# Local attention on eight cores: a new order of the calls of every engine, with the query projection between two transposes

## Chip, cores and metric

The kernel runs on the 8 cores of one Trainium2 chip; each core computes 512 of the 4096 tokens (2 batches of 2048), without any exchange between cores. The metric is the device time of the slowest core in microseconds.

## The reference

The input is x (2 x 2048 x 128), modulated by six vectors that come from a small product. The first half is a recurrent attention block with a gate and a feed-forward; the second half, which the change touches, is six layers of local attention with a feed-forward:

```python
for i in range(6):
    x = attn_layer(shift_tokens(x), Wqkv[i], q_scale[i], k_scale[i], Wo[i]) + x
    x = ffn_layer(shift_tokens(x), ln_g[i], ln_b[i], W1[i], b1[i], W2[i], b2[i]) + x
# attn_layer: 16 heads of 64; q, k, v = split(x @ Wqkv)
#   q, k = l2norm(q) * q_scale, l2norm(k) * k_scale, then rotary tables with a scale
#   attention of each window of 32 tokens to itself and to the window before, softmax(8 q k)
#   out @ Wo
# ffn_layer: layer norm, hg = x @ W1 + b1, then (a * gelu(gate)) @ W2 + b2 (inner width 341)
```

Everything is float32.

## The kernel before

The program is a row of blocks: modulation, norm and convolution, the recurrence, gate and feed-forward of the first half, and last `windowed_layers` (from about 810 us on). Each core holds a region of 768 tokens (its own 512 and 256 ahead of them that the windows reach back to), channels on partitions, in `xa` and `xb`.

`windowed_layers` cuts the region into tiles of 128 tokens. All tiles of the six layers are numbered through: N = 33 tiles j, 32 of which have queries (one has keys and values alone). The feed-forward is done in 17 parts of up to 256 tokens (two tiles); part p is woven into the iteration that follows its last tile. So an iteration is either a quiet one (a tile alone) or one with a feed-forward part. The first tiles of a layer may start while the last part of the layer before is still being worked on: `tokens` waits for the parts whose output it reads.

There is no planner. Each engine has one list of calls, written out by hand as the body of a loop over i, and every call waits on semaphores by itself; an engine executes its list in order. The calls for one tile j, with engine and line:

- POOL: `tokens` (L2018 to L2020) copies the tile with its halo into `xs`; `table` (L2029) makes the rotary table; `add_q` (L2035) and `add_k` (L2039) add the two rotary products; `probabilities` (L2045) multiplies the exponentials by the reciprocal sums.
- PE: `queries`, `keys`, `values` (all L2061, four matmul rows of 512 each) project; `turn_q` and `turn_k` (L2086, eight transposes each) turn queries and keys; `similar` (L2111) makes q k for two halves; `turn_p` (L2123) turns the probabilities, half 1 first; `outputs` (L2136) multiplies by the values; `mixed` (L2146) is the output projection. Feed-forward: `ff_sum` (L2154), `ff_in` 0 to 2 (L2165), `ff_out` (L2173).
- ACT: `squares` (L2206) of the projected queries (k = 0) or keys (k = 1); `norms` (L2211 to L2213) the reciprocal norms of both; `turned_q` (L2221) and `turned_k` (L2233) move transposes from PSUM to SBUF; `key_halo` (L2227); `values` (L2240); `softmax` (L2247, exponentials); `turned_p` (L2255); `outputs` (L2264); feed-forward calls from L2273 to L2309, among them two table loads (L2298, L2309).
- DVE: `query_parts` and `key_parts` (L2342 to L2344) make rotary products from PSUM; `query_norm` and `key_norm` (L2360, both helper `normed`) multiply by the reciprocal norms; `square_sums` (L2383); `masked` (L2389); `from_maximum` (L2398, L2399); `sums` (L2406, L2407); `add_output` (L2414); feed-forward: `ff_center` (L2420), `ff_normed` (L2426), `ff_hidden` 0 to 2 (L2432), `ff_residual` (L2439).
- SP: the DMAs that shift the values by a window (L1994, L1996), and the weights of the next layer.

PSUM banks are shared by fixed numbers: queries and keys of a projection use banks 0 and 1, so `queries` of tile j waits until `key_parts` of tile j - 1 has read them, and `keys` of tile j until `query_parts` of j has; the values and the transposed queries use banks 4 and 5, so `turn_q` waits until the values have been copied.

The order of PE's calls in the loop of before, for i (the feed-forward calls only where a part is woven in): `queries(i+2)`, `ff_sum 0`, `turn_q(i+1)`, `turn_k(i+1)`, `ff_sum 1`, `similar(i+1, 0)`, `turn_p(i, 1)`, `similar(i+1, 1)`, `ff_in 0`, `turn_p(i, 0)`, `keys(i+2)`, `ff_in 1`, `outputs(i)`, `ff_in 2`, `values(i+1)`, `ff_out`, `mixed(i)`.

Of the kernel before, what the change touches and what calls it, by code (L numbers as in the profile page):

```python
# [8 lines left out]
ALU = mybir.AluOpType  # L9
ACT = mybir.ActivationFunctionType  # L10
AX_X = mybir.AxisListType.X
# [3 lines left out]
P = 128  # L15
# [7 lines left out]
DH = 64  # L23
PAIRS = HEADS // 2
# [33 lines left out]
FIRST = LEAD - DEPTH * REACH  # L58
# [1844 lines left out]
def windowed_layers(nc, s, out):  # L1903
# [6 lines left out]
    a, ps, mod, xa = s.a, s.ps, s.mod, s.xa  # L1910
# [7 lines left out]
    N = BASE[DEPTH]  # L1918
# [3 lines left out]
    before = lambda j: sum(ATTENDS[:max(j, 0)])  # L1922
# [11 lines left out]
    with ExitStack() as c:  # L1934
        def sb(name, shape):
            return sbuf(nc, c, name, shape)
# [4 lines left out]
        tabs, masks, xb, vs, qt, kt, pt, biases = s.tabs, s.masks, s.xb, s.vs, s.qt, s.kt, s.pt, s.biases  # L1941
# [10 lines left out]
        s1 = sb("s1", [P, 2, PAIRS, 2 * WIN])  # L1952
        mx = sb("mx", [P, 2, PAIRS])
# [13 lines left out]
        QK0, FF0, S0, O0 = 0, 2, 4, 6  # L1967
        HALF = [slice(64 * e, 64 * e + 64) for e in range(2)]
# [6 lines left out]

        ssq_to = lambda j, k: before(j + 1) + j + 1 if k else before(j + 1) + max(j, 0)

        def tile(step, j, *more):
            if 0 <= j < N:
                step(j, *more)  # L1980

        def ff(step, i, *more):
            if i in WOVEN:
                step(WOVEN[i], *more)

        with nc.Block() as block:
# [20 lines left out]
            @block.gpsimd  # L2007
            def _(pool):
                own = Link(pool, q["pool"])

                def tokens(j):


                    l, t = PLACE[j]
                    past(pool, "xa_ready", sum(1 for m, lo, _, _ in PARTS if m < l and (m < l - 1 or lo < (t + 1) * TILE)))
                    past(pool, "v_mm", j - 1)
                    x = xs[:, j % 2]
                    own(pool.tensor_copy(x[0:64], xa[0:64, t * TILE + 1:(t + 1) * TILE + 1 + HALO]))  # L2018
                    own(pool.tensor_copy(x[64:128], xa[64:128, t * TILE:(t + 1) * TILE + HALO]))
                    pool.tensor_tensor(x[64:128, HALO:HALO + 1], x[64:128, HALO:HALO + 1], cols[64:128, t:t + 1],  # L2020
                                       ALU.mult).then_inc(q["xs"], 1)
                    pool.wait_ge(q["xs"], j + 1)

                def table(j):
                    l, t = PLACE[j]
                    if j == BASE[l]:
                        pool.wait_ge(s.attn_w_in[l % 2], (l // 2 + 1) * 48)
                    past(pool, "k_parts", j - 1)
                    pool.tensor_tensor(tab[:, j % 2].unsqueeze(1), tabs[:, t:t + 1, :], scales[:, l % 2].unsqueeze(1),  # L2029
                                       ALU.mult).then_inc(q["tab"], 1)  # L2030

                def add_q(j):
                    if ATTENDS[j]:
                        pool.wait_ge(q["q_parts"], before(j) + 1)
                        pool.tensor_tensor(qr[:], qr[:], t2[:], ALU.add).then_inc(q["q_added"], 1)  # L2035

                def add_k(j):
                    pool.wait_ge(q["k_parts"], j + 1)
                    pool.tensor_tensor(kr[:], kr[:], t3[:], ALU.add).then_inc(q["k_added"], 1)  # L2039

                def probabilities(j):
                    if ATTENDS[j]:
                        pool.wait_ge(q["sums"], before(j) + 1)
                        prh = pr[:].rearrange("p m f j -> p (m f) j")
                        pool.tensor_tensor(prh, prh, rs[:].unsqueeze(2).broadcast_to([P, 2 * PAIRS, 64]), ALU.mult)\  # L2045
                            .then_inc(q["p_ready"], 1)

                pool.wait_ge(s.tabs_in, 32)
                for i in range(-1, N + 2):
                    tile(add_q, i - 1)  # L2050
                    tile(tokens, i)
                    tile(add_k, i - 1)
                    tile(probabilities, i - 2)
                    tile(table, i + 1)

            @block.tensor
            def _(pe):
# [66 lines left out]
                                           pr[:, m, :, :].rearrange("p f j -> p (f j)"), s.ident)  # L2124
                    ins.then_inc(q["pt_mm"], 1)

                def outputs(j):
                    if not ATTENDS[j]:
                        return
                    pe.wait_ge(q["pt_in"], 4 * before(j) + 4)  # L2130
                    pe.wait_ge(q["v_in"], j + 1)
                    pe.wait_ge(q["v_shifted"], 32 * j + 16)
                    for k in range(2):
                        for m in range(PAIRS):
                            for e in range(2):
                                ins = pe.matmul(ps[HALF[e], O0 + k, 64 * m:64 * m + 64],  # L2136
                                                vs[:, j % 2, 1 - k, DH * (2 * m + e):DH * (2 * m + e) + DH],
                                                pt[:, m, 2 * k + e].rearrange("p f i -> p (f i)"), start=True, stop=True)
                        ins.then_inc(q["o_mm"], 1)

                def mixed(j):
                    if not ATTENDS[j]:
# [31 lines left out]
                                        stop=(j == NCH - 1))  # L2174
                    ins.then_inc(q["w2_mm"], 1)

                for i in range(-2, N + 1):
                    tile(queries, i + 2)
                    ff(ff_sum, i, 0)
                    tile(turn_q, i + 1)  # L2180
                    tile(turn_k, i + 1)
                    ff(ff_sum, i, 1)
                    tile(similar, i + 1, 0)
                    tile(turn_p, i, 1)
                    tile(similar, i + 1, 1)
                    ff(ff_in, i, 0)
                    tile(turn_p, i, 0)
                    tile(keys, i + 2)
                    ff(ff_in, i, 1)
                    tile(outputs, i)  # L2190
                    ff(ff_in, i, 2)
                    tile(values, i + 1)
                    ff(ff_out, i)
                    tile(mixed, i)

            @block.scalar
            def _(act):
                own = Link(act, q["act"])
# [110 lines left out]
                        act.preload_act_table_set(LN_EXP)  # L2309

                act.preload_act_table_set(LN_EXP)
                for i in range(-2, N + 1):
                    tile(softmax, i, 1)
                    ff(ff_values, i)
                    tile(squares, i + 2, 0)
                    ff(ff_squares, i)
                    tile(turned_q, i + 1)
                    tile(turned_k, i + 1)
                    ff(ff_rstd, i)
                    ff(ff_shift, i)  # L2320
                    tile(turned_p, i, 1)
                    ff(ff_gelu, i, 0)
                    tile(turned_p, i, 0)
                    ff(ff_gelu, i, 1)
                    tile(squares, i + 2, 1)
                    tile(outputs, i, 0)
                    ff(ff_gelu, i, 2)
                    tile(outputs, i, 1)
                    tile(values, i + 1)
                    tile(softmax, i + 1, 0)  # L2330
                    tile(norms, i + 2)
                    tile(key_halo, i + 2)

            @block.vector
            def _(dve):
                own = Link(dve, q["dve"])
# [53 lines left out]
                                          masks[:, PLACE[j][1], f, :].unsqueeze(1).broadcast_to([P, PAIRS, 64]), ALU.add)\  # L2390
                           .then_inc(q["s1_in"], 1)

                def from_maximum(j):
                    if not ATTENDS[j]:
                        return
                    for f in range(2):
                        dve.wait_ge(q["s1_in"], 2 * before(j) + f + 1)
                        own(dve.tensor_reduce(mx[:, f, :], s1[:, f], AX_X, ALU.max))  # L2398
                        dve.tensor_tensor(s1[:, f], s1[:, f], mx[:, f, :].unsqueeze(2).broadcast_to([P, PAIRS, 64]),  # L2399
                                          ALU.subtract).then_inc(q["smax"], 1)  # L2400

                def sums(j):
                    if ATTENDS[j]:
# [37 lines left out]
                       .then_inc(q["xa_ready"], 1)  # L2441

                dve.wait_ge(s.tabs_in, 32)
                for i in range(-2, N + 2):
                    tile(add_output, i - 1)
                    tile(query_norm, i + 1)
                    ff(ff_center, i)
                    tile(key_norm, i + 1)
                    tile(sums, i)
                    tile(query_parts, i + 2)  # L2450
                    ff(ff_normed, i)
                    tile(square_sums, i + 2, 0)
                    tile(masked, i + 1, 0)
                    tile(masked, i + 1, 1)
                    ff(ff_hidden, i, 0)
                    tile(from_maximum, i + 1)
                    ff(ff_hidden, i, 1)
                    tile(key_parts, i + 2)
                    ff(ff_hidden, i, 2)
                    tile(square_sums, i + 2, 1)  # L2460
                    ff(ff_residual, i)

                for b in range(2):
# [91 lines left out]
```

## Time and profile before

| what | value |
|---|---|
| median of 3 runs | 1538.46 us (1537.98 to 1540.59) |
| the profiled execution | 1530.04 us |
| its span on the slowest core | 1528.2 us (cores: 1517.8 to 1528.2) |
| mean granted TensorE clock of the cores | 0.857 to 0.866 |
| busy: PE, DVE, ACT, POOL | 1200.3, 1161.8, 907.2, 706.1 us |
| chain that ended last, by engine | PE 27%, ACT 10%, issue 5%, DVE 4%, POOL 1% |

Busy time is the sum of the spans of an engine's instructions. PE is TensorE, DVE is VectorE, ACT is ScalarE, POOL is GpSimd, SP is SyncE. The granted clock is given as a share of 2.4 GHz, so 0.5 is 1.2 GHz. A line of the timeline has the start from the beginning of the span, the duration, engine, line and operation, the tiles, and in brackets how long the engine had stood idle and what released it. Neighbouring instructions of one line are merged (x4: four of them).

### The profile page before, as it was taken

What the parts mean: (1) busy time and instruction counts of PE and PEld (TensorE: products, weight loads), DVE (VectorE), ACT (ScalarE), POOL (GpSimd) and SP (SyncE); (2) the same over time, 40 slices, a digit from 0 to 9 for tenths busy, and PEclk for the clock granted to TensorE, in tenths of its full rate; (3) what the DMA queues carried; (4) which work ended last, traced back from release to release, by engine and by line L of the source; (5) the groups of instructions that cost most, each with busy time, mean ns of one, the idle gap of its engine ahead of it and who ended that gap; (6) DMA issues with size and microseconds to landing.
All of it is one profiled execution on the core that took longest, in us unless ns stands there. A gap on an engine that the chain in (4) does not pass through costs nothing. (4 is left out here: it accounts for less than half of the span.)

```text
span 1528.2 us, 54246 instructions; the slowest of 8 cores (1517.8 to 1528.2 us)
## 1 busy us (share of the span) xinstructions
PE 1200.3 (79%) x22822; PEld 889.1 (58%) x22822; DVE 1161.8 (76%) x2979; ACT 907.2 (59%) x1849; POOL 706.1 (46%) x687
## 2 busy tenths in 40 slices
PE   4145788888888889897775788888788888888885
PEld 2034666666666677776542566666466565666663
DVE  5578989999899888663354888887778888888861
ACT  4245555555566666463242577777667777777762
POOL 0326666676667776664113444333433344333420
PEclk9566878777698989798876999999999999999996
DMA  2200000000000000000032011210120031211100
GB/s 55 62 1 2 4 3 4 4 4 4 3 4 4 4 4 5 3 5 4 4 104 73 26 29 29 74 57 29 57 74 20 24 102 29 90 40 29 29 15 21
DMA packets 23363, 43.17 MB, mean 28 GB/s; under 512 B 4849, under 2 KB 15537, under 8 KB 22354
## 3 DMA queue, kind: packets, MB, share of 16 engines
q1 hardware_dynamic: 23122, 39.71, 8.9%
q8 instruction: 181, 2.97, 0.8%
q14 instruction: 60, 0.49, 0.1%
HBM read 22.27 MB, written 0.26 MB: 15 GB/s over the span
## 5 line engine op out<-in xcount | busy, mean ns | idle before, releaser
L2061 PE MATMUL ps<-layer_wqkv,xs 128*128 128x512 f32 x392 | 194.3, 620 | 15.2 <-POOL xs L2020 5.8
L1460 DVE TENSOR_TENSOR_SCAN ps<-small_consts,ps 128x64 f32<-128x64 f32 x512 | 150.0, 293 | 22.9 <-DVE rc_resets L1414 0.9
L547 POOL TENSOR_TENSOR rc_state_decayed<-rc_state,rc_p 128x256 f32<-128x256 f32 x128 | 91.2, 713 | 89.9 <-DVE rc_state L1475 88.8
L2111 PE MATMUL ps<-kt,qt 128*64 128x64 f32 x2048 | 84.4, 244 | 56.4 <-ACT kt L2233 56.4
L2045 POOL TENSOR_TENSOR pr<-pr,rs 128x1024 f32<-128x1024 f32 x32 | 60.9, 1902 | 141.7 <-DVE rs L2407 141.7
L2018 POOL COPY xs<-xa 64x160 f32<-64x160 f32 x33 | 10.2, 309 | 241.9 <-PE ps L2061 184.2
L1447 DVE TENSOR_TENSOR ps<-rc_thresholds,ps 128x60 f32<-128x60 f32 x512 | 113.0, 221 | 10.5
L2111 PEld LDWEIGHTS ps<-kt,qt 128*64 128x64 f32 x2048 | 76.1, 156 | 71.3 <-issue 71.3
L2061 PEld LDWEIGHTS ps<-layer_wqkv,xs 128*128 128x128 f32 x392 | 70.4, 197 | 72.0 <-issue 69.6
L2255 ACT ACTIVATE pt<-ps 64x512 f32<-64x512 f32 x128 | 75.5, 590 | 60.5 <-PE ps L2123 58.6
L789 PE MATMUL ps<-rc_ux,rc_kd_rows 32*64 32x128 f32 x1024 | 67.7, 334 | 30.5 <-DVE rc_ux L1469 28.4
L2206 ACT ACTIVATE squares<-ps 128x1024 f32<-128x1024 f32 x65 | 66.4, 1022 | 40.8 <-PE ps L2061 40.6
L2039 POOL TENSOR_TENSOR kr<-kr,k_parts 128x1024 f32<-128x1024 f32 x33 | 77.8, 2359 | 14.9 <-DVE k_parts L2344 12.4
L2035 POOL TENSOR_TENSOR qr<-qr,q_parts 128x1024 f32<-128x1024 f32 x32 | 77.3, 2416 | 14.6 <-DVE q_parts L2344 14.6
L2383 DVE TENSOR_REDUCE rn<-squares 128x16 f32<-128x1024 f32 x65 | 78.5, 1207 | 0.0
L2221 ACT ACTIVATE qt<-ps 64x1024 f32<-64x1024 f32 x64 | 65.2, 1019 | 20.8 <-PE ps L2086 19.3
L1475 DVE TENSOR_TENSOR rc_state<-rc_state_decayed,ps 128x256 f32<-128x256 f32 x128 | 53.0, 414 | 31.5 <-PE ps L789 30.1
L2136 PEld LDWEIGHTS ps<-pt,vs 128*64 128x64 f32 x2048 | 63.6, 140 | 18.9 <-ACT pt L2255 13.5
L2360 DVE TENSOR_TENSOR qr<-qr,rn 128x1024 f32<-128x1024 f32 x32 | 66.9, 2090 | 9.1 <-ACT rn L2213 9.1
L2136 PE MATMUL ps<-pt,vs 128*64 128x64 f32 x2048 | 68.0, 226 | 1.7 <-ACT pt L2255 1.7
L746 PE MATMUL ps<-conv_out,rc_w 128*128 128x128 f32 x304 | 58.8, 341 | 12.8 <-ACT rc_k_raw L1225 12.7
L1469 DVE TENSOR_TENSOR rc_ux<-ps,small_consts 128x128 f32<-128x128 f32 x128 | 36.4, 285 | 42.4 <-PE ps L780 41.8
(320 smaller groups left out, 3511.5 us busy)
## 6 DMA issues: line engine op xcount, KB each, us to landing
vs<-vs SPq DMA_DIRECT2D x33, 384.0 KB, 3.5
layer_wqkv<-in_wqkv SPq DMA_DIRECT2D x6, 1536.0 KB, 8.8
vs<-vs SPq DMA_DIRECT2D x32, 128.0 KB, 3.4
layer_wo_pairs<-in_wo SPq DMA_DIRECT2D x6, 512.0 KB, 9.2
layer_w<-in_w SPq DMA_DIRECT2D x6, 341.0 KB, 7.7
layer_w<-in_w SPq DMA_DIRECT2D x6, 192.0 KB, 6.5
x_stream<-in_x SPq DMA_DIRECT2D x4, 256.0 KB, 7.4
gate_wff<-in_L_attn_Wff SPq DMA_DIRECT2D x3, 256.0 KB, 3.6
```

The source lines that it names most:

```text
L547: return pool.tensor_tensor(out, x, y, ALU.mult)
L789: ins = pe.matmul(ps[HALF[k // 2], DS + k % 2, 0:2 * DK], kdx[QUAD[k], par, t, :], ux[QUAD[k]].rearrange("p m v -> p (m v)"), start=True, ...
L1447: dve.tensor_tensor(at_link(k)[:, :, :, 1:], of_block, at_link(k)[:, :, :, 0:1].broadcast_to([P, 2, 2, NTH]), ALU.is_gt).then_inc(q["above ...
L1460: dve.tensor_tensor_scan(links[:, to:to + SCAN], s.ratios, links[:, link(k):link(k) + SCAN], 0.0, ALU.mult, ALU.add).then_inc(q["resets"], 1)
L2035: pool.tensor_tensor(qr[:], qr[:], t2[:], ALU.add).then_inc(q["q_added"], 1)
L2039: pool.tensor_tensor(kr[:], kr[:], t3[:], ALU.add).then_inc(q["k_added"], 1)
L2061: ins = pe.matmul(ps[:, bank0 + m, :], xs[:, j % 2, HALO:HALO + TILE], wqkv[:, l % 2, col + 512 * m:col + 512 * m + 512], start=True, stop ...
L2111: ins = pe.matmul(ps[HALF[k], S0 + f, 64 * m:64 * m + 64], qt[:, m, n, :], kt[:, m, WIN * n:WIN * n + 2 * WIN], start=True, stop=True)
L2136: ins = pe.matmul(ps[HALF[e], O0 + k, 64 * m:64 * m + 64], vs[:, j % 2, 1 - k, DH * (2 * m + e):DH * (2 * m + e) + DH], pt[:, m, 2 * k + e ...
L2255: act.activation(pt[HALF[f], 4 * h:4 * h + 4, :, f, :].rearrange("p m n i -> p (m n) i"), ps[HALF[f], O0 + h, :].rearrange("p (n i) -> p n ...
L2360: return dve.tensor_tensor(heads(dst[:]), heads(dst[:]), rn[:, norm:norm + HEADS].unsqueeze(2).broadcast_to([P, HEADS, DH]), ALU.mult)
L2383: dve.tensor_reduce(dst, heads(sq[:, k, :]), AX_X, ALU.add).then_inc(q["ssq"], 1)
```

## The change

It changes the sequence of the calls in the loop bodies of POOL, PE, ACT and DVE, and widens the bounds of all these loops to the same pair (a call outside 0 to N - 1 does nothing). `outputs` on PE and `from_maximum` on DVE are split into their two halves, so that a feed-forward call can stand between them. No instruction is added or removed, and all waits stay with their calls.

```diff
+        FIRST, LAST = -5, N + 4
...
@@ POOL
-                for i in range(-1, N + 2):
-                    tile(add_q, i - 1)
-                    tile(tokens, i)
-                    tile(add_k, i - 1)
+                for i in range(FIRST, LAST):
                     tile(probabilities, i - 2)
                     tile(table, i + 1)
+                    tile(add_q, i)
+                    tile(tokens, i + 1)
+                    tile(add_k, i)
@@ PE
-                for i in range(-2, N + 1):
+                for i in range(FIRST, LAST):
+                    tile(turn_q, i + 1)
+                    ff(ff_sum, i, 0)
                     tile(queries, i + 2)
-                    ff(ff_sum, i, 0)
-                    tile(turn_q, i + 1)
                     tile(turn_k, i + 1)
                     ff(ff_sum, i, 1)
...
                     ff(ff_in, i, 1)
-                    tile(outputs, i)
+                    tile(outputs, i, 0)
                     ff(ff_in, i, 2)
+                    tile(outputs, i, 1)
                     tile(values, i + 1)
@@ ACT
-                for i in range(-2, N + 1):
+                for i in range(FIRST, LAST):
+                    ff(ff_shift, i - 1)
+                    tile(turned_p, i - 1, 1)
+                    ff(ff_gelu, i - 1, 0)
+                    tile(turned_p, i - 1, 0)
+                    ff(ff_gelu, i - 1, 1)
+                    tile(squares, i + 1, 1)
+                    tile(outputs, i - 1, 0)
+                    ff(ff_gelu, i - 1, 2)
+                    tile(outputs, i - 1, 1)
+                    tile(norms, i + 1)
+                    tile(softmax, i, 0)
                     tile(softmax, i, 1)
+                    tile(values, i)
+                    tile(key_halo, i + 1)
                     ff(ff_values, i)
+                    tile(turned_q, i + 1)
+                    ff(ff_squares, i)
                     tile(squares, i + 2, 0)
-                    ff(ff_squares, i)
-                    tile(turned_q, i + 1)
                     tile(turned_k, i + 1)
                     ff(ff_rstd, i)
-                    ff(ff_shift, i)
-                    tile(turned_p, i, 1)
-                    ff(ff_gelu, i, 0)
-                    tile(turned_p, i, 0)
-                    ff(ff_gelu, i, 1)
-                    tile(squares, i + 2, 1)
-                    tile(outputs, i, 0)
-                    ff(ff_gelu, i, 2)
-                    tile(outputs, i, 1)
-                    tile(values, i + 1)
-                    tile(softmax, i + 1, 0)
-                    tile(norms, i + 2)
-                    tile(key_halo, i + 2)
@@ DVE
-                for i in range(-2, N + 2):
+                for i in range(FIRST, LAST):
                     tile(add_output, i - 1)
-                    tile(query_norm, i + 1)
                     ff(ff_center, i)
                     tile(key_norm, i + 1)
                     tile(sums, i)
...
                     tile(square_sums, i + 2, 0)
                     tile(masked, i + 1, 0)
                     tile(masked, i + 1, 1)
+                    tile(from_maximum, i + 1, 0)
                     ff(ff_hidden, i, 0)
-                    tile(from_maximum, i + 1)
+                    tile(from_maximum, i + 1, 1)
                     ff(ff_hidden, i, 1)
+                    tile(square_sums, i + 2, 1)
+                    ff(ff_hidden, i, 2)
                     tile(key_parts, i + 2)
-                    ff(ff_hidden, i, 2)
-                    tile(square_sums, i + 2, 1)
+                    tile(query_norm, i + 2)
                     ff(ff_residual, i)
```

## Rows read from the trace of the kernel before

**Rows 1.** Windows: busy us of each engine, granted clock, DMA share, GB/s.
```profile
830.00:1500.00 670.00, 558.19 (x6055) 407.15 (x6056) 539.37 (x700) 474.27 (x757) 258.30 (x219) 0.96 0.15 44
```

**Rows 2.** Waits, 830 to 1500 us: total us, times, longest us.
```profile
...
POOL xs L2018 <- DVE xa L2439: 57.7, 6, 9.7
PE ps L2111 <- ACT kt L2233: 56.4, 32, 2.2
...
```

**Rows 3.** Timeline of an iteration without feed-forward, from `keys` on.
```profile
996.35 2.05 PE L2061 MATMUL ps<-layer_wqkv,xs 128*128 128x512 f32 x4
...
998.49 1.02 ACT L2206 ACTIVATE squares<-ps 128x1024 f32<-128x1024 f32 x1 [0.63 <-PE ps L2061]
999.55 1.23 DVE L2342 TENSOR_TENSOR kr<-ps,tab 128x1024 f32<-128x1024 f32 x1 [0.59 <-ACT squares L2206]
...
1002.46 0.31 POOL L2018 COPY xs<-xa 64x160 f32<-64x160 f32 x1 [7.70 <-PE ps L2061]
...
1003.50 2.36 POOL L2039 TENSOR_TENSOR kr<-kr,k_parts 128x1024 f32<-128x1024 f32 x1
1003.80 0.31 ACT L2211 ACTIVATE rn<-rn,norm_biases 128x32 f32<-128x32 f32 x1
...
1004.85 2.09 DVE L2360 TENSOR_TENSOR qr<-qr,rn 128x1024 f32<-128x1024 f32 x1 [0.42 <-ACT rn L2213]
```

**Rows 4.** Timeline of an iteration with feed-forward and what follows it.
```profile
970.92 1.15 PE L2111 MATMUL ps<-kt,qt 128*64 128x64 f32 x32 [1.04 <-ACT kt L2233]
...
973.67 1.13 PE L2165 MATMUL ps<-ff_values,layer_w 128*128 128x256 f32 x4
...
975.07 1.88 PE L2061 MATMUL ps<-layer_wqkv,xs 128*128 128x512 f32 x4
...
980.70 1.88 PE L2061 MATMUL ps<-layer_wqkv,xs 128*128 128x512 f32 x4
...
985.50 1.88 PE L2061 MATMUL ps<-layer_wqkv,xs 128*128 128x512 f32 x4
...
987.35 1.06 PE L2086 MATMUL ps<-small_consts,qr 128*128 128x128 f32 x8
...
988.48 1.06 PE L2086 MATMUL ps<-small_consts,kr 128*128 128x128 f32 x8
988.51 2.06 ACT L2221 ACTIVATE qt<-ps 64x1024 f32<-64x1024 f32 x2
...
990.59 1.02 ACT L2233 ACTIVATE kt<-ps 128x1024 f32<-128x1024 f32 x1
...
991.76 1.15 PE L2111 MATMUL ps<-kt,qt 128*64 128x64 f32 x32 [2.22 <-ACT kt L2233]
```

**Rows 5.** Timeline: `keys` of three more iterations.
```profile
955.93 1.88 PE L2061 MATMUL ps<-layer_wqkv,xs 128*128 128x512 f32 x4
...
1154.12 1.88 PE L2061 MATMUL ps<-layer_wqkv,xs 128*128 128x512 f32 x4
...
1195.06 1.88 PE L2061 MATMUL ps<-layer_wqkv,xs 128*128 128x512 f32 x4
```

**Rows 6.** Windows and timeline: the granted clock, and `similar` in it.
```profile
952.00:954.00 2.00, 2.00 (x29) 1.60 (x25) 1.17 (x2) 0.54 (x1) 2.00 (x1) 0.58 0.05 8
...
953.30 1.98 PE L2111 MATMUL ps<-kt,qt 128*64 128x64 f32 x32
```

**Rows 7.** Timeline: DVE and POOL instructions that overlap.
```profile
971.59 0.74 POOL L2029 TENSOR_TENSOR tab<-rotary_tables,layer_qk_scales 128x256 f32<-128x256 f32 x1
...
1081.27 2.58 DVE L2360 TENSOR_TENSOR qr<-qr,rn 128x1024 f32<-128x1024 f32 x1
...
1082.73 1.72 POOL L2029 TENSOR_TENSOR tab<-rotary_tables,layer_qk_scales 128x256 f32<-128x256 f32 x1
...
1183.81 2.36 POOL L2039 TENSOR_TENSOR kr<-kr,k_parts 128x1024 f32<-128x1024 f32 x1
...
1184.22 3.04 DVE L2360 TENSOR_TENSOR qr<-qr,rn 128x1024 f32<-128x1024 f32 x1
```

More of the change, by code:

```diff
@@ L2125, in turn_p, with outputs @@
                     ins.then_inc(q["pt_mm"], 1)
-                def outputs(j):
+                def outputs(j, k):
                     if not ATTENDS[j]:
                         return
[L2130 to L2139, printed above, removed]
+                    if k == 0:
+                        pe.wait_ge(q["pt_in"], 4 * before(j) + 4)
+                        pe.wait_ge(q["v_in"], j + 1)
+                        pe.wait_ge(q["v_shifted"], 32 * j + 16)
+                    for m in range(PAIRS):
+                        for e in range(2):
+                            ins = pe.matmul(ps[HALF[e], O0 + k, 64 * m:64 * m + 64],
+                                            vs[:, j % 2, 1 - k, DH * (2 * m + e):DH * (2 * m + e) + DH],
+                                            pt[:, m, 2 * k + e].rearrange("p f i -> p (f i)"), start=True, stop=True)
+                    ins.then_inc(q["o_mm"], 1)
                 def mixed(j):
@@ L2391, in masked, with from_maximum @@
                            .then_inc(q["s1_in"], 1)
-                def from_maximum(j):
+                def from_maximum(j, f):
                     if not ATTENDS[j]:
                         return
[L2396 to L2400, printed above, removed]
+                    dve.wait_ge(q["s1_in"], 2 * before(j) + f + 1)
+                    own(dve.tensor_reduce(mx[:, f, :], s1[:, f], AX_X, ALU.max))
+                    dve.tensor_tensor(s1[:, f], s1[:, f], mx[:, f, :].unsqueeze(2).broadcast_to([P, PAIRS, 64]),
+                                      ALU.subtract).then_inc(q["smax"], 1)
                 def sums(j):
```

## The prediction

> **What bounds the kernel now.** I read the stretches first. The change touches only the last stage, local attention with its feed-forward; it runs from 830 to 1500 us, and in those 670 us PE is busy 558, DVE 539, ACT 474, POOL 258 [rows 1]. No engine is full, so the period of a tile comes from a loop that passes through several engines. The waits name two of its places: PE waits 56.4 us in 32 waits, 1.8 each, for the transposed keys before `similar`, and POOL waits six times for the feed-forward of the layer before [rows 2].
>
> Then the order of time, counted from the start K of a tile's `keys` on PE. After an iteration without feed-forward [rows 3], K = 996.35: squares end at K+3.2, `key_parts` starts there, `square_sums` follows, then (after `values` and a softmax on ACT) `norms` at K+7.5, and `query_norm` runs from K+8.5 to K+10.6. That `query_norm` needs 2.09 us, where 1.1 to 1.2 would do without `add_k`, on POOL from K+7.15 (it ends 1.09 after that, as below). In a feed-forward iteration [rows 4] PE has no gap from `keys` at 975.07 through `values`, `queries` at 985.50, the query transposes at 987.35 and the key transposes at 988.48; then ACT moves the queries (2.06 us) and the keys (1.02), and PE stands 2.22 us before `similar` at 991.76.
>
> The starts of `keys` two apart give the period of a pair (one tile with feed-forward, one without): 955.93 to 996.35 is 40.4 us, 1154.12 to 1195.06 is 40.9; in the second the next layer's tokens wait for the residual [rows 3, 5].
>
> **The clock.** Behind the long PE gap the granted clock falls to the lower of its levels, 1.2 GHz: 952 to 954 us shows 0.58, and 32 `similar` matmuls take 1.98 us there against 1.15 at 2.4 GHz [rows 4, 6]. With the transposes of P around them, `similar` to `keys` takes 4.59 us in the slowed tile (991.76 to 996.35); in the warm feed-forward tile it takes 4.15 (970.92 to 975.07), about 3.1 without the `ff_in` of 1.13 inside it [rows 3, 4]. So a slowed tile costs some 1.4 us, and the slow `similar` rows are in about 8 of the 15 pairs.
>
> **The SBUF lock.** DVE's `query_norm` and POOL's adds exclude each other. One that starts 0.4 us after `add_k` takes 3.04 us and ends 1.09 after it. The other way round, `table` starts while `query_norm` runs and takes 1.72 us in place of 0.74 [rows 7]. Who is first keeps it.
>
> **The change part by part.** No instruction is added or removed, no DMA either. (1) SP is untouched; POOL's list is only rotated, with the same sequence add_q, tokens, add_k, probabilities, table: nothing. (2) The wider loop bounds add calls that do nothing: nothing. (3) DVE: `square_sums` of the keys goes ahead of `key_parts`, `query_norm` from the head of the next iteration to just behind `key_parts`. (4) ACT: `norms` goes ahead of softmax and `values`; `turned_q` ahead of the query squares. (5) PE: `queries` goes between the transposes; `outputs` is halved around the last `ff_in`. (6) `from_maximum` is halved around `ff_hidden` 0.
>
> After an iteration without feed-forward: squares end K+3.2, sums K+4.4, norms K+4.8 to 5.8, `key_parts` (2.3 us, three instructions) ends K+6.7. `query_norm` starts at once; tokens start K+6.1 and are done K+7.1, so `add_k` comes second, and `query_norm` has the lock: 1.2 us, done K+7.9, 2.7 earlier than before [rows 3]. `values` on ACT stands behind both softmaxes, to K+8.05; the query transposes need its bank, so they run K+8.2 to 9.3. What is late next is `add_k`: from K+7.9, held back 0.75, to K+10.3, so `key_norm` ends at K+11.9 with the feed-forward's centering before it. `queries` (behind `ff_sum`) run K+10.1 to 12.0, key transposes to 13.1. On ACT the query squares (1.02) now stand between `turned_q` (to K+11.5) and `turned_k`; they wait for `queries`: 12.1 to 13.1, `turned_k` to 14.3, `similar` at 14.45. `query_parts` waits for those squares as well, K+13.3 to 15.6, `probabilities` hides beside it. `keys` of the feed-forward tile come at K+18.65; before K+19.14 [rows 3, 4]. Gain 0.5.
>
> Then PE is the limit. `ff_in` 1 waits for `keys` and for `ff_hidden` 0 (the halved `from_maximum` costs nothing, as the keys cover it; without them 0.3). `ff_in` 2 now waits some 0.3 for `ff_hidden` 1, which both output halves covered. `values` come at K+24.9, before K+24.8: the first gain is used up. `query_norm` runs from K+27.5, its transposes as soon as `mixed` ends, K+29.9; `queries` to 32.8; key transposes 32.8 to 33.9, no earlier than before (K+32.55). But the queries were moved meanwhile: `turned_q` 31.1 to 33.2, squares to 34.2, `turned_k` to 35.2, `similar` at K+35.35 against K+35.83 [rows 4]. The PE gap before it is 1.5 us, not 2.2. With a warm clock the next `keys` come 3.2 later, K+38.6, against 40.4: 1.8 us gained of which 1.4 is the clock; DVE, at masks till K+39.2, sets nothing before `square_sums` at K'+3.2.
>
> In six pairs the tokens wait for `ff_residual`, which now stands behind `query_norm`. Tokens end K+30.3, hidden by the query transposes; `add_k` only at K+32.6, `key_norm` 33.9, `similar` 36.4, `keys` 39.6, against 40.9: 1.3 gained. The DMA that shifts V starts with `values`, 1.0 us later; it has over 10 us until `outputs`: nothing. Tiles not in pairs (some five steps) gain about 1 each.
>
> Sum: nine pairs at 1.8, six at 1.3, five single steps at 1.0: 29 us with a warm clock throughout. The clock is bounded by nothing gained (29 less 8 by 1.4 is 18) and all; a PE gap of 1.5 us is nearer to the 2.2 that goes slow half the time than to none, so I take half: 23, and 3 off for hand-overs that I set at 0.15 us: **20 us**. The profiled execution took 1530.04 us (span 1528.2), so 1510. The runs' median is 1538.46, 8.4 above it; 1538.46 less 20 is **1518.5**.
>
> **Rivals.** (a) *The lock goes to POOL.* In the feed-forward iteration `norms` end at K+27.45, behind a table load, and tokens at K+27.85: `query_norm` is first by 0.4 us. If `norms` are later by more than that, `add_k` takes the lock, `query_norm` ends at K+31.4 in place of 28.7, and now `queries`, too, stand behind it: transposes K+31.5, queries 34.4, squares 35.8, `turned_k` 36.8, `similar` K+37.0, 1.1 later than before. That can't be in the six iterations whose tokens wait for the residual; in the other 11 it is 12 us lost, against 8 won in the six: 4 us slower, 1543. If the quiet iterations lose the lock as well (margin 1.4 us), `similar` comes at K+16.5 there, not 15.0, another 22 us: 1565. For it: the margin, and that `query_norm` meets `add_k` in the rows of before. Against: `key_parts` itself releases `add_k`, and DVE is by then in the next call. The Trainium skill, "GPSIMD Engine Reference", section "Key points", states that GpSimd shares its SBUF interfaces with VectorE, with contention where a DVE instruction has two SBUF inputs; `query_norm` has two, so the rule speaks against putting it where `add_k` is released, and by it alone the result would be (a)'s 1543. By the rows it depends on who comes first.
> (b) *A wash.* The query squares in front of `turned_k` and the key sums in front of `key_parts` (1.0 and 1.2 us on the loop) eat all, and the clock stays: 15 pairs at 0 to 0.3, 1534 to 1539. For it: PE has no gap in half of the pair, and no work is removed.
> (c) *Everything warm.* 29 us and some of the later gaps: 1505 to 1509.
> That the order does not do what it says is no rival: every wait stays with its call, only the sequence differs.
>
> **How the numbers follow.** Forecast (15 to 24 us faster): 0.45. (c): 0.15. A smaller gain, 4 to 14 us, as half of a term fails: 0.12. (b): 0.10. (a): 0.18. Faster by over 0.2%, about 3 us and what a measurement of this kernel can tell: 0.45 + 0.15 + 0.12 = 0.72. Within it: 0.09. Slower: 0.18 of (a) and 0.01 of (b). The range leaves out the better part of (c) and the double price of (a): 1504 to 1545. The forecast's own range is 1514 to 1523.
>
> **What would show it.** Right: `query_norm` at 1.2 us, at once behind `key_parts`; `add_k` after it; PE's wait before `similar` near 1 to 1.5 us, and fewer 1.98 us `similar` rows; pairs of 38.6 to 39.6 us. Wrong: `query_norm` near 3 us and ending 1.1 after `add_k`; `queries` waiting behind it; PE waiting long for `norms`' chain; pairs of 40.5 or more.

## The result and the profile after

The kernel after takes 1513.26 us (median of 6 runs, 1509.2 to 1535.8) where the kernel before takes 1538.22 (6 runs beside it): ratio 0.984, 95% interval 0.9807 to 0.9872. The longest of the six executions, 1535.8 us, is one in which the cores of one die ran at a lower clock (0.82); the ratio leaves it out. The profiled execution took 1509.81 us, with a span of 1507.9 on its slowest core (cores 1492.0 to 1507.9).

The first answer is the waits of 830 to 1475 us on that core (core 2): total us, times, longest us.

```profile
POOL xs L2020 <- PE ps L2063: 162.0, 25, 12.9
...
POOL xs L2020 <- DVE xa L2441: 61.4, 6, 10.3
...
DVE kr L2363 <- POOL kr L2041: 37.5, 27, 2.4
PE ps L2113 <- ACT kt L2236: 34.4, 32, 1.3
...
PE ps L2088 <- DVE kr L2363: 23.6, 30, 1.9
```

All lines moved by two or three: L2113 is `similar`, L2363 the two norms, L2041 `add_k`, L2236 `turned_k`. PE's wait before `similar` went from 56.4 to 34.4 us [rows 2]. New is a wait of DVE's `key_norm` for `add_k`, 37.5 us in 27 times, which is the place where the change put the late work.

The windows of the stage show the same work of PE in fewer microseconds: 562.9 busy of 645, 87%, where it was 558.2 of 670, 83% [rows 1]. The mean granted clock is the same, 0.96.

```profile
830.00:1475.00 645.00, 562.91 (x6040) 405.36 (x6040) 510.29 (x700) 473.31 (x756) 284.96 (x220) 0.96 0.15 45
...
1463.00:1508.00 45.00, 26.10 (x143) 18.44 (x138) 6.23 (x14) 13.64 (x22) 1.90 (x1) 0.59 0.06 18
```

The timeline of one pair of tiles (start, duration, engine, operation; idle time and releaser in brackets), from `keys` on, answers to [rows 3, 4]:

```profile
953.53 1.88 PE L2063 MATMUL ps<-layer_wqkv,xs 128*128 128x512 f32 x4
...
959.53 0.68 DVE L2347 TENSOR_TENSOR k_parts<-ps,tab 128x512 f32<-128x512 f32 x1
960.13 1.21 DVE L2363 TENSOR_TENSOR qr<-qr,rn 128x1024 f32<-128x1024 f32 x1
960.25 1.15 POOL L2022 TENSOR_TENSOR xs<-xs,core_columns 64x1 f32<-64x1 f32 x1
961.48 2.36 POOL L2041 TENSOR_TENSOR kr<-kr,k_parts 128x1024 f32<-128x1024 f32 x1
961.49 1.06 PE L2088 MATMUL ps<-small_consts,qr 128*128 128x128 f32 x8 [0.36 <-DVE qr L2363]
...
963.01 1.88 PE L2063 MATMUL ps<-layer_wqkv,xs 128*128 128x512 f32 x4
...
967.65 1.15 PE L2113 MATMUL ps<-kt,qt 128*64 128x64 f32 x32 [0.83 <-ACT kt L2236]
...
971.80 1.88 PE L2063 MATMUL ps<-layer_wqkv,xs 128*128 128x512 f32 x4
...
980.32 1.23 DVE L2363 TENSOR_TENSOR qr<-qr,rn 128x1024 f32<-128x1024 f32 x1
980.45 1.27 POOL L2021 COPY xs<-xa 64x160 f32<-64x160 f32 x1
...
988.24 1.15 PE L2113 MATMUL ps<-kt,qt 128*64 128x64 f32 x32 [1.27 <-ACT kt L2236]
...
991.48 1.88 PE L2063 MATMUL ps<-layer_wqkv,xs 128*128 128x512 f32 x4
```

`query_norm` starts at once behind `key_parts` and takes 1.21 us (1.2 in all 31 tiles of this core after 840 us; before, 27 of the 31 took more than 1.5 us, and the mean of all was 2.09). `add_k` is second, `queries` stands between the transposes, and the gap before `similar` is 0.83 and 1.27 us, not 1.04 and 2.22 [rows 4]. The pair takes 37.95 us, against 40.4 before [rows 3, 5].

Where the 20.3 us between the two spans (1528.2 and 1507.9) lie: on these two cores, the first full step's `keys` come 2.1 us later (859.59, before 857.49); from there to the last projection (`values` of the last tile) it is 603.5 us in place of 629.1, 25.6 won; and the tail behind them takes 44.8 us in place of 41.6, with a granted clock of 0.59 in its window where 41 us at the end of before have 0.68. The stretch from the first full step's `keys` to the last projection is called the loop below. Over all eight cores the loop has a mean of 598.3 us, before 627.0: 28.7 us won. Of that 5.1 us are lost ahead of it, 3.1 of them before the first projection of the stage, where the change touches nothing (814.8 us in place of 811.7), and 2.1 us in the tail.

### The profile page after: what moved, and what is told of

Same layout as the page of the kernel before. It is cut to its first block and busy times, and to the rows that moved or that the text cites. A ratio compares the mean times of both kernels' runs of the same rounds, so it can differ in the third digit from the quotient of the medians.

```text
span 1507.9 us, 54246 instructions; the slowest of 8 cores (1492.0 to 1507.9 us)
## 1 busy us (share of the span) xinstructions
PE 1209.7 (80%) x22822; PEld 892.8 (59%) x22822; DVE 1134.1 (75%) x2979; ACT 906.5 (60%) x1849; POOL 730.7 (48%) x687
## 5 line engine op out<-in xcount | busy, mean ns | idle before, releaser
L2258 ACT ACTIVATE pt<-ps 64x512 f32<-64x512 f32 x128 | 75.6, 590 | 56.4 <-PE ps L2125 54.4
L2113 PE MATMUL ps<-kt,qt 128*64 128x64 f32 x2048 | 81.6, 239 | 34.4 <-ACT kt L2236 34.4
L2113 PEld LDWEIGHTS ps<-kt,qt 128*64 128x64 f32 x2048 | 73.6, 152 | 49.3 <-issue 49.3
L2386 DVE TENSOR_REDUCE rn<-squares 128x16 f32<-128x1024 f32 x65 | 78.9, 1214 | 18.0 <-ACT squares L2209 16.5
L2041 POOL TENSOR_TENSOR kr<-kr,k_parts 128x1024 f32<-128x1024 f32 x33 | 81.3, 2462 | 17.5 <-DVE k_parts L2347 15.2
L2224 ACT ACTIVATE qt<-ps 64x1024 f32<-64x1024 f32 x64 | 65.2, 1018 | 26.9 <-PE ps L2088 25.6
L2138 PE MATMUL ps<-pt,vs 128*64 128x64 f32 x2048 | 71.6, 227 | 1.7 <-ACT pt L2258 1.7
L2363 DVE TENSOR_TENSOR kr<-kr,rn 128x1024 f32<-128x1024 f32 x33 | 41.3, 1252 | 38.1 <-POOL kr L2041 37.5
L2148 PEld LDWEIGHTS ps<-ot,layer_wo_pairs 128*128 128x128 f32 x512 | 63.4, 196 | 9.1 <-issue 7.6
```

The source lines that it names most:

```text
L2113: ins = pe.matmul(ps[HALF[k], S0 + f, 64 * m:64 * m + 64], qt[:, m, n, :], kt[:, m, WIN * n:WIN * n + 2 * WIN], start=True, stop=True)
L2138: ins = pe.matmul(ps[HALF[e], O0 + k, 64 * m:64 * m + 64], vs[:, j % 2, 1 - k, DH * (2 * m + e):DH * (2 * m + e) + DH], pt[:, m, 2 * k + e ...
L2258: act.activation(pt[HALF[f], 4 * h:4 * h + 4, :, f, :].rearrange("p m n i -> p (m n) i"), ps[HALF[f], O0 + h, :].rearrange("p (n i) -> p n ...
L2363: return dve.tensor_tensor(heads(dst[:]), heads(dst[:]), rn[:, norm:norm + HEADS].unsqueeze(2).broadcast_to([P, HEADS, DH]), ALU.mult)
L2386: dve.tensor_reduce(dst, heads(sq[:, k, :]), AX_X, ALU.add).then_inc(q["ssq"], 1)
```

## The experiments

Each takes the kernel after and moves calls (the three with one engine's new list alone take the kernel before); none changes what is computed. Ratios are to the kernel before, with 95% intervals. A "slow" `query_norm` is one above 1.5 us.

**`norms` behind `values` and the first softmax on ACT.** It makes `norms` late, so that `add_k` comes first. `values` also goes ahead of both softmaxes, so the softmax is late too.

```diff
@@ ACT
                     tile(outputs, i - 1, 1)
+                    tile(values, i)
+                    tile(softmax, i, 0)
                     tile(norms, i + 1)
-                    tile(softmax, i, 0)
                     tile(softmax, i, 1)
-                    tile(values, i)
```

> The changed kernel with ACT's norms put back behind values and the first softmax. Theory (query_norm must reach the SBUF lock before add_k): norms then end about K+8.6 in quiet iterations and K+29.4 with feed-forward, after the tokens (K+7.1, K+27.9), so add_k takes the lock, most query_norm take 2 to 3 us and end 1.08 us after add_k; similar comes 1.5 to 2 us later in each iteration; 1540 to 1565 us, the whole gain gone. Rival (the gain comes from PE's order, query_norm's place in time does not matter): query_norm may be slow, but the time stays within 1510 to 1522.

Measured: 1588.59 us, 1.034 (1.0292 to 1.0389), above the expected range. `query_norm` is slow in 24 of 32 tiles. Waits of 830 to 1500 us, then the timeline of one tile:

```profile
PE ps L2088 <- DVE qr L2363: 76.0, 30, 5.8
...
DVE qr L2363 <- ACT rn L2216: 50.8, 28, 2.2
```

```profile
979.90 2.34 POOL L2041 TENSOR_TENSOR kr<-kr,k_parts 128x1024 f32<-128x1024 f32 x1
...
981.26 2.07 DVE L2363 TENSOR_TENSOR qr<-qr,rn 128x1024 f32<-128x1024 f32 x1 [1.66 <-ACT rn L2216]
...
983.48 1.06 PE L2088 MATMUL ps<-small_consts,qr 128*128 128x128 f32 x8 [2.96 <-DVE qr L2363]
```

`query_norm` ends 1.09 us after `add_k` (983.33 and 982.24), and now `queries` and the key transposes stand behind it. The direction is that of rival (a), the price is above it: 52 us over the kernel before beside it (1536.68), where I had 27 at its double. Only three of the eleven quiet steps between two steps with feed-forward are as worked out (`similar` at K+16.3 to K+16.6, forecast K+16.5); in the other eight it comes at K+17.4 to K+18.1. One of them, with `keys` at 1182.80:

```profile
1191.14 2.08 DVE L2363 TENSOR_TENSOR qr<-qr,rn 128x1024 f32<-128x1024 f32 x1 [1.66 <-ACT rn L2216]
...
1193.14 0.28 DVE L2416 TENSOR_TENSOR xb<-xa,ps 128x128 f32<-128x128 f32 x1
...
1195.86 0.42 DVE L2422 SCALAR_TENSOR_TENSOR ff_values<-ps,ff_values 128x256 f32<-128x256 f32 x1 [2.45 <-PE ps L2156]
1196.20 1.22 DVE L2363 TENSOR_TENSOR kr<-kr,rn 128x1024 f32<-128x1024 f32 x1
```

DVE's `add_output` (L2416) stands behind the slow norm, the sums of the feed-forward wait for it, and `ff_center` (L2422) waits for them ahead of `key_norm`. The prediction's price left this second path out. Nor are the steps whose tokens wait for the residual as worked out: they take 22.6 to 24.7 us, before 21.7 to 22.1, and (a) had counted them as 8 us won.

**`query_norm` at the head of the next iteration**, as before, the rest as after.

```diff
@@ DVE
                     tile(add_output, i - 1)
+                    tile(query_norm, i + 1)
...
-                    tile(query_norm, i + 2)
                     ff(ff_residual, i)
```

> The changed kernel with DVE's query_norm back at the head of the next iteration, behind add_output; all else as changed. Theory: add_k has the lock by then and add_output waits for mixed, query_norm ends near K+10.5 and K+31.5 in place of K+7.9 and K+28.7, and queries stand behind it on PE: 3 us or more lost in a pair, 1555 to 1570 us. Rival (PE's order alone): 1510 to 1522.

Measured: 1594.11 us, 1.0382 (1.0334 to 1.043), above the expected range; 27 slow, mean 2.33 us. So the new PE order without the early `query_norm` is worse than the old order.

**`queries` first on PE**, ACT as after.

```diff
@@ PE
+                    tile(queries, i + 2)
+                    ff(ff_sum, i, 0)
                     tile(turn_q, i + 1)
-                    ff(ff_sum, i, 0)
-                    tile(queries, i + 2)
                     tile(turn_k, i + 1)
```

> The changed kernel with PE's queries back ahead of the query transposes; ACT keeps turned_q ahead of the query squares. Theory: the query transposes come 1.9 us later, turned_q (2.06) and then the squares (1.02) stand in line before turned_k, similar 1 to 1.6 us later in each iteration, 1535 to 1550 us. Rival (DVE's early query_norm is all of the gain): 1510 to 1520.

Measured: 1581.16 us, 1.0293 (1.0245 to 1.034), above the expected range, with every `query_norm` at 1.2 us. Waits of 830 to 1500 us:

```profile
ACT qt L2224 <- PE ps L2088: 81.7, 30, 6.4
...
PE ps L2113 <- ACT kt L2236: 56.4, 30, 3.3
```

ACT stands at `turned_q` for transposes that now come behind `queries`, and the query squares stand behind that: the same 56.4 us before `similar` as before the change. `similar` runs at the lower clock in 19.3 tiles of a core, in the kernel after in 3.6. At 1.4 us each (below) that is 22 of the 64 us by which the loop is longer than after (662.7 and 598.3).

**`queries` first and the query squares ahead of `turned_q`**: both pairs in the old order, the early `query_norm` kept.

```diff
@@ PE, beside the edit above
@@ ACT
-                    tile(turned_q, i + 1)
-                    ff(ff_squares, i)
                     tile(squares, i + 2, 0)
+                    ff(ff_squares, i)
+                    tile(turned_q, i + 1)
```

> As the run with the queries first on PE, and ACT's query squares also back ahead of turned_q, so that only the place of the pair queries and squares is undone. Theory: behind an iteration with feed-forward similar comes at K+36.0 in place of K+35.35, after a quiet one no later: 0.65 us in each of 15 pairs, 1520 to 1527 us, with PE's wait before similar back at 2.2 us and the slower clock in some of the pairs. Rival (DVE's early query_norm is all): 1510 to 1516.

Measured: 1523.11 us, 0.9922 (0.9879 to 0.9965). With this pair undone about half of the gain is left: the early norm with the rest of the new order brings that half, and `queries` between the transposes, with ACT's order to match, the other. The loop is 612.1 us, between 627.0 and 598.3. A good part of the second half is the clock: `similar` is slow in 9.1 tiles of a core and not in 3.6, by 1.4 us each 8 of the 13.8 us.

**`ff_residual` ahead of `query_norm`.**

```diff
@@ DVE
-                    tile(query_norm, i + 2)
                     ff(ff_residual, i)
+                    tile(query_norm, i + 2)
```

> The changed kernel with two neighbouring DVE calls exchanged at the end of the body: ff_residual (0.48 us) stands in front of query_norm. Nothing else moves. Lock theory: residual waits for ff_out (K+28.1), so in the 11 iterations with feed-forward whose tokens do not wait for it add_k, ready at K+27.9, gets the lock first; query_norm takes about 3 us there and ends 2.6 us later, queries behind it; in the six others the tokens come 1 us earlier. 11 times 1.6 less 6 times 0.5: 1520 to 1532 us, and the slow query_norm number about 11. Rival (the lock costs little by itself, the order of the waits does it): half a microsecond at most in each, 1510 to 1518, query_norm at 1.2 us.

Measured: 1530.74 us, 1.0003 (0.9962 to 1.0044). The time is in the range, the reason only in part: 3 slow norms, not 11. One of them, with the residual in front:

```profile
984.64 2.37 POOL L2041 TENSOR_TENSOR kr<-kr,k_parts 128x1024 f32<-128x1024 f32 x1
984.80 0.49 DVE L2441 SCALAR_TENSOR_TENSOR xa<-ps,layer_vectors,xb 128x256 f32<-128x256 f32 x1 [0.99 <-PE ps L2175]
985.21 2.88 DVE L2363 TENSOR_TENSOR qr<-qr,rn 128x1024 f32<-128x1024 f32 x1
...
988.23 1.06 PE L2088 MATMUL ps<-small_consts,qr 128*128 128x128 f32 x8 [1.68 <-DVE qr L2363]
```

In the other feed-forward steps the norm keeps its 1.2 us but starts later, since the residual waits for `ff_out`. And the clock takes its part: `similar` runs at the lower clock in 10 to 12 tiles of each core, in the kernel after in 3.6. At 1.4 us each (below) that is 10 of the 18.4 us by which the loop is longer (616.7 and 598.3).

**DVE's new list alone, ACT's new list alone, PE's new list alone**, each in the kernel before.

> The kernel before with the new order on DVE alone (PE, ACT and POOL in the old one). Theory (the early query_norm pays only with norms ahead of softmax and values on ACT): the lock is lost as before, query_norm ends where it ended, the residual and the tokens behind it are later in the six iterations that wait for them: 1540 to 1560 us. Rival (DVE's order is the gain by itself): 1510 to 1525.

Measured: 1589.01 us, 1.0353 (1.0308 to 1.0398), 24 slow norms.

> The kernel before with the new order on ACT alone. Theory: norms come early, but DVE's key sums and query_norm stand where they stood, so nothing starts earlier, and the query squares now wait behind turned_q though queries are done first on PE: query_parts about 1 to 3 us later, 1545 to 1570 us. Rival (the early norms are the gain): 1515 to 1530.

Measured: 1607.79 us, 1.0473 (1.0423 to 1.0523), 27 slow norms, mean 2.34 us.

> The kernel before with PE's new list alone. Theory (the gain needs ACT, DVE and PE together): `query_norm` is as late as before (from K+8.5), the query transposes end at K+12, `queries` follow to K+14 and the key transposes stand behind them; ACT has the query squares ahead of `turned_q`, so nothing is moved before `queries` are done: `similar` comes 2 to 3 us later in every tile, 32 tiles by 2 to 3 us on the loop, 1590 to 1630 us. Rival: PE's order is what gains (the new place of `queries`), then 1515 to 1535.

Measured: 1704.46 us, 1.1086 (1.1057 to 1.1115). One quiet tile of it, whose `keys` start at 1048.24:

```profile
1058.82 1.94 PE L2088 MATMUL ps<-small_consts,qr 128*128 128x128 f32 x8 [2.97 <-DVE qr L2363]
...
1061.00 2.33 PE L2063 MATMUL ps<-layer_wqkv,xs 128*128 128x512 f32 x4
...
1063.44 1.02 ACT L2209 ACTIVATE squares<-ps 128x1024 f32<-128x1024 f32 x1 [5.43 <-PE ps L2063]
...
1064.71 2.05 ACT L2224 ACTIVATE qt<-ps 64x1024 f32<-64x1024 f32 x2
...
1067.94 1.35 PE L2113 MATMUL ps<-kt,qt 128*64 128x64 f32 x32 [2.59 <-ACT kt L2236]
```

The chain is the expected one: late norm, transposes, `queries`, squares, only then `turned_q`. `similar` comes at K+19.7 where it was at K+15.0 [rows 4, 5], 4.7 us later, not 2 to 3, and the granted clock of 830 to 1440 us falls to 0.87. Each of the three kernels is slower than its expected range. Against the kernel before beside it each list alone loses 54 to 168 us; together they win 25.

**`sums` ahead of `key_norm`, whole and in part.** In the first kernel the reduction and the reciprocal of the softmax sums both go to the head of DVE's list. The reciprocal releases POOL's `probabilities`, so POOL has a large add or product to run when `key_norm` comes. In the second only the reduction goes there.

```diff
@@ DVE: all of sums
                     tile(add_output, i - 1)
+                    tile(sums, i)
                     ff(ff_center, i)
                     tile(key_norm, i + 1)
-                    tile(sums, i)
@@ DVE: the reduction alone
                     tile(add_output, i - 1)
+                    tile(sums, i, 0)
                     ff(ff_center, i)
                     tile(key_norm, i + 1)
-                    tile(sums, i)
+                    tile(sums, i, 1)
```

> The changed kernel with DVE's sums ahead of ff_center and key_norm, into the 1.2 to 1.7 us in which DVE waits for add_k. Plain count of work: DVE has 1.2 us less to do behind key_norm, 1505 to 1512 us. Lock theory: with feed-forward the probabilities on POOL are then released before key_norm and follow add_k without a gap; they hold the lock for 1.9 us, key_norm ends 1.08 us after them, 1.6 us later than now: 1520 to 1540 us, key_norm at 2.5 to 3 us in about 17 tiles.

> The kernel after, but of `sums` only the reduction is moved ahead of the centering and `key_norm`; the reciprocal, which releases POOL's `probabilities`, stays behind `key_norm`. It is the control to sums_ahead. Lock theory: POOL stays quiet while `key_norm` runs, so `key_norm` takes 1.2 to 1.3 us in nearly all tiles; the reduction (0.6 to 1.1 us) lies in DVE's wait for `add_k`, and the time is that of the kernel after within 0.5%: 1508 to 1520 us. Rival: it was DVE's order itself that cost sums_ahead its 68 us (the key transposes stand behind the reduction on DVE); then most of that loss comes again, 1550 us or more with `key_norm` near 1.2.

Measured: 1581.32 us, 1.03 (1.0256 to 1.0343), 41 us above the expected range, and 1510.09 us, 0.9819 (0.9776 to 0.9863), inside it. The timeline of the first kernel, then of the second:

```profile
978.28 1.90 POOL L2047 TENSOR_TENSOR pr<-pr,rs 128x1024 f32<-128x1024 f32 x1
978.42 2.84 DVE L2363 TENSOR_TENSOR kr<-kr,rn 128x1024 f32<-128x1024 f32 x1 [0.30 <-POOL kr L2041]
```

```profile
967.40 1.23 DVE L2363 TENSOR_TENSOR kr<-kr,rn 128x1024 f32<-128x1024 f32 x1 [0.23 <-POOL kr L2041]
...
968.87 1.90 POOL L2047 TENSOR_TENSOR pr<-pr,rs 128x1024 f32<-128x1024 f32 x1 [1.57 <-DVE rs L2410]
```

In the first, `key_norm` ends 1.08 us after `probabilities` (981.26 and 980.18); 30 of 33 are slow. The two kernels differ in when a reciprocal of 0.25 us is issued, and by 71 us. So it is the lock that costs, not the reduction's place in DVE's list. The lock as a cause is shown here in a place that the change did not touch. The slow norms themselves are 30 times 1.5 us, 45 of the 77 us by which the loop is longer (673.7 and 596.5). Some ten more tiles of a core with `similar` at the lower clock are another 15; the rest is not worked out.

**The halves undone.**

```diff
@@ PE
                     ff(ff_in, i, 1)
                     tile(outputs, i, 0)
-                    ff(ff_in, i, 2)
                     tile(outputs, i, 1)
+                    ff(ff_in, i, 2)
@@ DVE
-                    tile(from_maximum, i + 1, 0)
                     ff(ff_hidden, i, 0)
+                    tile(from_maximum, i + 1, 0)
                     tile(from_maximum, i + 1, 1)
```

> The kernel after with `outputs` on PE in one piece behind `ff_in` 1 and `from_maximum` on DVE in one piece behind `ff_hidden` 0, as in the kernel before. Theory by the prediction's working: the halved `from_maximum` costs nothing and saves nothing, and whole outputs cover the wait of `ff_in` 2 for `ff_hidden` 1 that the halved ones left (0.3 us in 17 iterations): 1508 to 1516 us, no difference that can be measured or 1 to 5 us better. Rival: the halves are part of the gain (they let the softmax and the turn of P begin earlier), 0.5 to 1 us in each of 17 iterations lost: 1520 to 1532.

Measured: 1518.31 us, 0.9884 (0.9855 to 0.9912), between the two expectations; the intervals of this kernel and of the kernel after overlap, so that the halves gain at all is not shown by the time. Its trace has something more exact than its time. Three norms of the slowest core take 3.3 to 3.4 us. One of them:

```profile
1135.04 0.60 ACT L2267 ACTIVATE ot<-ps 128x512 f32<-128x512 f32 x1
...
1136.55 2.36 POOL L2041 TENSOR_TENSOR kr<-kr,k_parts 128x1024 f32<-128x1024 f32 x1 [0.37 <-DVE k_parts L2347]
1136.58 3.41 DVE L2363 TENSOR_TENSOR qr<-qr,rn 128x1024 f32<-128x1024 f32 x1 [0.18 <-ACT rn L2216]
...
1140.14 1.07 PE L2088 MATMUL ps<-small_consts,qr 128*128 128x128 f32 x8 [2.40 <-DVE qr L2363]
```

`outputs` in one piece finishes later, ACT's copy of its second half stands ahead of `norms`, and `query_norm` comes 0.03 us behind `add_k`. It pays 2.2 us for that. The three steps concerned, begun by the `keys` at 1128.51, 1229.65 and 1332.20, take 20.2, 21.4 and 21.2 us in place of 18.9, 18.8 and 18.6 in the kernel after, with `similar` at the higher clock in both: a lost lock costs 1.3 to 2.6 us of the loop. All eight cores show the same three. In the kernel after, `norms` are done 0.36 us before `key_parts` in the first of them (1132.16 and 1132.52), and nothing is lost. So the halves buy the margin; I had costed them at nothing. The loop is 609.8 us, 11.5 more than after: 6.5 of them are these three steps, and in the six whose tokens wait for the residual `similar` comes 0.6 to 0.9 us later. Which of the two halvings does it was not tried.

**`add_k` on DVE**, behind `query_norm`, as a candidate for better than after.

```diff
@@ POOL
-                    tile(add_k, i)
@@ DVE
+                def add_k(j):
+                    dve.wait_ge(q["k_parts"], j + 1)
+                    dve.tensor_tensor(kr[:], kr[:], t3[:], ALU.add).then_inc(q["k_added"], 1)
...
                     tile(query_norm, i + 2)
+                    tile(add_k, i + 2)
```

> The kernel after with `add_k` moved from POOL to DVE, directly behind `query_norm`. Theory: no hand-over to POOL and no lock between `query_norm` and `add_k`; the add takes about 1.2 us in place of 2.36, so `key_norm` ends some 2.4 us after `query_norm` in place of 4.2. In the tiles where `turned_k` waits for the query squares anyway nothing comes of it; in the six tight pairs, and where PE waits for `key_norm` (0.3 to 0.4 us by the rows), 0.3 to 0.6 us each: 1503 to 1512 us. Rival: DVE has 32 more instructions of 1.2 us, 38 us of 1134 busy, ahead of the residual that the tokens wait for; it becomes the bound, 1515 to 1535 us.

Measured: 1505.68 us, 0.9804 (0.978 to 0.9828). The add takes 1.24 us in place of 2.46. Of the six tight steps two gain 0.7 and 0.8 us, the other four take the same or 0.2 us longer; three other feed-forward steps gain 0.8 or 0.9 each. The quiet ones lose: 19.0 to 19.2 us in place of 18.3, as `add_output` stands behind the add. The loop is 596.0 us, 2.3 less than after, and the clock alone would give that: `similar` is slow in 1.1 tiles of a core in place of 3.6. The median is the lowest of all kernels here, but its interval overlaps those of the kernel after and of the reduction moved ahead, so that it is better is likely and not shown.

## Why the prediction was right, and where it was not

The forecast was 1518.5 us in 1504 to 1545; it is 1513.26. As a difference, 20 us were forecast, 25.0 measured between the medians, 1 us beyond the forecast's own 15 to 24 and short of rival (c). (The prediction says that its range leaves out the better part of (c); 1505 to 1509 lies inside it.)

- **`query_norm` keeps the lock**: as forecast, 1.2 us in every tile, done at K+7.8 (K+7.9 forecast). The Trainium skill, "GPSIMD Engine Reference", section "Key points", names the shared SBUF interfaces and contention where a DVE instruction has two SBUF inputs. The traces agree, with the numbers above: which of the two starts first decides who waits.
- **Quiet steps**: forecast K+18.65 against K+19.14, measured 18.27 against 19.27 in clean steps. The term of 0.5 us is 1.0. `queries` start at K+9.5, not K+10.1, and all behind them moves up: the query squares at K+11.65 (12.1), `similar` at K+14.1 (14.45). This is the term that was mis-sized, in some 15 steps.
- **Feed-forward steps**: forecast 19.95 us, measured 19.68, against 19.92 before where the clock is high. PE's gap was forecast as 1.5 us and is 1.27. Where the tokens wait for the residual I had 21.0 us; it is 20.6 to 21.1, before 21.7 to 22.1.
- **The clock**: taken at half of the slowed tiles. Tiles with a `similar` half above 1.5 us: 6 to 10 on a core before, mean 7.25; after 1 to 7, mean 3.6. The same step of before takes 21.28 us on a core where it is slow and 19.93 on another, 1.35. So 3.6 tiles by 1.4 is 5 us, the size that was taken. The mean granted clock of 830 to 1475 us, 0.96 in both, does not show it; only the rows do.
- **The sum**: of the 28.7 us of the loop 5 are the clock and 23 the order; the forecast had 15 for the order, with the hand-overs off. The 3 us for hand-overs were not lost. What I had not in the sum at all: 2.0 us between the first projection and the loop and 2.1 in the tail, in the mean of the cores, which leaves 24.6. In the profiled executions 3.1 more come ahead of the stage, where the change touches nothing. So the forecast of the profiled time (1510, measured 1509.81) is closer than its working, and that is luck.
- **Rival (a)**: its mechanism is the one that the experiments bring about at will, but its price was too low. One lost lock costs 2.2 us at the norm where it is met at its start and 1.3 to 2.6 in the step; `add_output` and the feed-forward's sums wait behind the norm, and the steps with the late residual, which I took as won, lose as well. With `norms` late the time is 1588.59, far outside the range; how much of that is the late softmax of the same edit is not shown.
- **The prices of the losing orders**: the seven kernels that are about 3% or more slower than before were all expected to be slower, and all lie 24 to 74 us above the upper end of what was expected. The working followed one path through a step. What it left out, where a trace was followed, are calls behind the late one on its own engine, and the lower clock: `similar` is slow in 15 to 23 tiles of a core with ACT's or PE's list alone, `queries` first or all of `sums` ahead, which by 1.4 us each is 15 to 22 us more. With `norms` or `query_norm` late it is in 5 and 1 tiles, so there the clock is not the reason.
- **Not seen ahead**: POOL's small calls also wait for `query_norm`. The 64x1 product of the tokens takes 1.15 us there, not 0.19, and a copy 1.27, not 0.32. By luck this costs little, as `add_k` has to wait for the same instruction.

Still open is what makes the clock fall in one core and not in another at the same gap. Open too is how the gain divides between the lock itself (0.9 us of each norm) and the earlier place of the norm: no run takes `add_k` out of the way in the order of before.

## What to carry to other kernels

Where two engines exclude each other, find who comes first in each iteration and by what margin; the margin is worth more than the instruction's own time, since starts 0.03 us apart went with a norm 2.2 us longer. Releasing POOL's long product a moment later than DVE's short one cost nothing here, and the other way round cost 71 us. Price a loss by what stands behind the late call on its own engine too, not by one path alone. Orders of several engines' lists are one change: each list alone made the kernel 3.5 to 11% slower, all of them 1.6% faster, so a search that moves one engine at a time would have thrown each of them away.

## What the runs showed of the hardware

- A DVE product of two SBUF inputs that starts behind a POOL add of 1024 elements per partition ends 1.08 to 1.09 us after it, wherever it started: durations of 2.07, 2.88 and 3.41 us with starts 1.36, 0.57 and 0.03 us behind POOL's. Within some 0.2 us the starts in the trace do not say who wins. In the kernel with the residual first DVE's norm keeps its time and POOL's add waits, though it has the earlier start:

```profile
1099.50 3.59 POOL L2041 TENSOR_TENSOR kr<-kr,k_parts 128x1024 f32<-128x1024 f32 x1 [0.68 <-DVE k_parts L2347]
1099.67 1.21 DVE L2363 TENSOR_TENSOR qr<-qr,rn 128x1024 f32<-128x1024 f32 x1
```

- The other way round, even POOL's copies of one input (0.32 us) are held back by a DVE product that started first, to 1.27 us.
- Two kinds of DVE instruction were not held. With one input in PSUM: in the kernel with the residual first, `ff_residual` at 984.80 took 0.49 us beside an `add_k` of 984.64 to 987.01. And a reduction over 1024 elements: with the reduction alone ahead, it took 1.21 us beside `add_k`, and `add_k` its 2.37:

```profile
964.92 1.21 DVE L2408 TENSOR_REDUCE rs<-pr 128x16 f32<-128x1024 f32 x1
...
964.93 2.37 POOL L2041 TENSOR_TENSOR kr<-kr,k_parts 128x1024 f32<-128x1024 f32 x1
```
